# Toeplitz products in fp32 without a split, signs of w2 on VectorE, and a new order on all queues

### Which function is being tuned?

```python
def ternary(w):
    scale = max(mean(abs(w)), 1e-8)
    return clip(round(w / scale), -1, 1)

def ffn(x):                          # 128 -> 512 -> 128
    h = gelu(x @ ternary(W1).T + b1)
    return h @ ternary(W2).T + b2

def mixer(u):
    z = rmsnorm(u) @ in_proj.T       # 128 -> 384
    x2, x1, v = split(causal_conv3(z) + short_b)
    h = sum_s residues[:, s] * exp(log_poles[:, s] * t)
    xv = x1 * v
    y = (causal_long_conv(xv, h) + xv * D_skip) * x2
    y = y @ out_proj.T + u
    zm = rmsnorm(y)
    return y + (gelu(zm @ l1.T) * (zm @ l2.T)) @ l3.T

x = x + 0.5 * ffn(layernorm(x))
x = x + mixer(layernorm(x))
x = x + 0.5 * ffn(layernorm(x))
```

### Which lines change?

The Toeplitz products take `t_mat` and `xvT` in fp32, one product for each of the 32 in place of three. The splits of `xvT` on ScalarE, GpSimd and VectorE and the split of the impulse go away. The signs of w2 are computed on VectorE. A first activation of the Exp table stands near the start of ScalarE's queue, and the one at its end is gone. The order of the calls is new on TensorE, ScalarE, VectorE and GpSimd, and the numbers of `keep_warm` products differ. The diff, cut:

```diff
             def toeplitz():
                 pe.wait_ge(x2_stored, NB)
                 pe.wait_ge(t_placed, 16 * QUADS)
-                pe.wait_ge(xvT_split, NB)
-                pe.wait_ge(xvT_rest, NB - 1)
-                pe.wait_ge(xvT_last, 1)
+                pe.wait_ge(xvT_done, PIECES)
                 for n in range(C):
-                    for part, rhs in ((0, xvT_hi), (0, xvT_lo), (1, xvT_hi)):
-                        pe.matmul(ps_y[:, n, :], tm_parts[:, n, :, part], rhs[:, n, :],
-                                  start=n % NM == 0 and part == 0 and rhs is xvT_hi, stop=False, skip_group_check=True)
+                    pe.matmul(ps_y[:, n, :], t_mat[:, n, :], xvT[:, n, :], start=n % NM == 0, stop=False,
+                              skip_group_check=True)
...
             keep_warm(ps_x2, 10)
             spread_poles()
-            keep_warm(ps_x2, 5)
+            keep_warm(ps_x2, 6)
             ffn_transpose(0)
-            keep_warm(ps_x2, 3)
             total(0)
             keep_warm(ps_x2, 7)
+            ffn_up(0, 0)
             total(1)
-            ffn_up(0, 0)
             ffn_transpose(1)
             ffn_up(0, 1)
             keep_warm(ps_x2, 7)
-            down_first(0, 0)
             ffn_up(1, 0)
             ffn_up(1, 1)
+            down_first(0, 0)
             ffn_transpose(2)
...
             carried(1)
+            add_u(1)
             add_u(0)
-            add_u(1)
             keep_warm(ps_x1, 3)
             project_out(0)
-            keep_warm(ps_x1, 1)
             project_out(1)
+            keep_warm(ps_x1, 5)
             project_out(2)
-            keep_warm(ps_x1, 11)
+            project_out(3)
+            keep_warm(ps_x2, 5)
             z_transpose(0)
             z_transpose(1)
-            project_out(3)
             project_out(4)
...
             act.wait_ge(consts, 1)
             clear_taps(0)
+            warm_table(0, ACT.Exp)
             clear_taps(1)
             clear_taps(2)
+            decays()
             clear_taps(3)
-            clear_taps(4)
-            decays()
             q_powers()
-            clear_taps(5)
-            clear_taps(6)
+            v_powers()
             weight_sum(0)
             ffn_split_hi(0)
-            v_powers()
-            clear_taps(7)
+            warm_table(1, ACT.Gelu)
             weight_sum(1)
-            warm_table(1, ACT.Gelu)
+            clear_taps(4)
             ffn_gelu(0, 0)
             ffn_gelu(0, 1)
             ffn_split_hi(1)
             ffn_gelu(0, 2)
             ffn_gelu(0, 3)
+            clear_taps(5)
             ffn_gelu(1, 0)
...
             ffn_gelu(7, 3)
-            warm_table(0, ACT.Exp)
...
+            spread_decays()
             ffn_norm(0)
-            spread_decays()
-            signs()
+            signs(0)
             row_stats(FFN1, 1)
+            threshold(0)
             aggregate(FFN1, 1)
-            threshold(0)
             ternary_w1(0)
-            ternary_w1(1)
             ffn_split_lo(0)
             ffn_norm(1)
+            ternary_w1(1)
+            signs(1)
             threshold(1)
             row_stats(FFN1, 2)
+            row_stats(FFN1, 3)
+            aggregate(FFN1, 2)
+            ffn_split_lo(1)
             ternary_w2()
-            aggregate(FFN1, 2)
-            row_stats(FFN1, 3)
-            ffn_split_lo(1)
             aggregate(FFN1, 3)
             ffn_norm(2)
+            ffn_split_lo(2)
             ffn_norm(3)
-            ffn_split_lo(2)
...
+            pool.memset(brow[:], 0.0).then_inc(brow_zeroed, 1)
             pool.memset(q_mat[:], 0.0).then_inc(q_zeroed, 1)
...
             inverse_root(FFN1, 1)
-            signs_w2()
-            pool.memset(brow[:], 0.0).then_inc(brow_zeroed, 1)
-            q_low()
             bias_second()
             bias_first()
             inverse_root(FFN1, 2)
             inverse_root(FFN1, 3)
+            q_low()
             mixer_weights()
             state_inputs()
```

More of the change, by code:

```diff
@@ L105, in macaron_core @@
         q_all, q_pairs = sb("q_all", [P, NM, C]), sb("q_pairs", [P, NM, C])
-        h_cols, h_rows = sb("h_cols", [P, C]), sb("h_rows", [P, C])
+        h_cols = sb("h_cols", [P, C])
         impulse = sb("impulse", [P, HW])
@@ L112, in parts @@
             return t.bitcast(F16).rearrange("p n (t h) -> p n t h", h=2)
-        imp_parts = impulse[:, :].bitcast(F16).rearrange("p (t h) -> p t h", h=2)
-        q_parts, qm_parts, tm_parts = parts(q_pairs[:, :, :]), parts(q_mat[:, :, :]), parts(t_mat[:, :, :])
+        q_parts, qm_parts = parts(q_pairs[:, :, :]), parts(q_mat[:, :, :])
         FFN1, MIX, FFN2 = range(3)
@@ L131, in macaron_core @@
         xv = sb("xv", [P, L])
-        xvT, xvT_hi, xvT_lo = sb("xvT", [P, C, NC]), sb("xvT_hi", [P, C, NC], F16), sb("xvT_lo", [P, C, NC], F16)
+        xvT = sb("xvT", [P, C, NC])
         x2_raw, x2T = sb("x2_raw", [P, K - 1 + L]), sb("x2T", [P, L])
@@ L171, in macaron_core @@
         (q_args, q_exp, q_ready, v_exp, v_ready, decay_exp, decay_ready, h_summed, h_turned,
-         skip_added, impulse_ready) = (
+         impulse_ready) = (
             sem("q_args"), sem("q_exp"), sem("q_ready"), sem("v_exp"),
             sem("v_ready"), sem("decay_exp"), sem("decay_ready"), sem("h_summed"), sem("h_turned"),
-            sem("skip_added"), sem("impulse_ready"))
+            sem("impulse_ready"))
         (ffn1_stat, ffn1_rstd, ffn2_stat, ffn2_rstd) = (
@@ L186, in macaron_core @@
             sem("ln_rstd"), sem("mix_normed"), sem("mix_T"), sem("mix_hi"), sem("mix_lo"))
-        (v_mm, x1_mm, x2_mm, v_copied, xv_done, xvT_done, xvT_split, xvT_rest, xvT_last, x2_stored, x2_tap, x2_second, x2_done) = (
-            sem("v_mm"), sem("x1_mm"), sem("x2_mm"), sem("v_copied"), sem("xv_done"), sem("xvT_done"),
-            sem("xvT_split"), sem("xvT_rest"), sem("xvT_last"), sem("x2_stored"), sem("x2_tap"), sem("x2_second"), sem("x2_done"))
+        (v_mm, x1_mm, x2_mm, v_copied, xv_done, xvT_done, x2_stored, x2_tap, x2_second, x2_done) = (
+            sem("v_mm"), sem("x1_mm"), sem("x2_mm"), sem("v_copied"), sem("xv_done"), sem("xvT_done"), sem("x2_stored"), sem("x2_tap"), sem("x2_second"), sem("x2_done"))
         (state_mm, scanned, state_split, state_rest, conv_mm) = (
@@ L632, in _ @@
             ffn_up(2, 0)
-            ffn_transpose(3)
             ffn_up(2, 1)
             down_first(1, 0)
+            ffn_transpose(3)
             down_last(1, 0)
@@ L650, in _ @@
             v_hi(0)
+            v_lo(0)
             mix_transpose(1)
-            v_lo(0)
             x1_hi(0)
@@ L655, in _ @@
             v_hi(1)
+            v_lo(1)
             mix_transpose(2)
-            v_lo(1)
             x1_hi(1)
@@ L660, in _ @@
             v_hi(2)
+            mix_transpose(3)
             v_lo(2)
-            mix_transpose(3)
             x1_hi(2)
@@ L697, in _ @@
             gate_up(1, 1)
-            gate_up(1, 2)
             z_transpose(3)
             gate_down(0)
+            gate_up(1, 2)
+            z_transpose(4)
             gate_up(2, 0)
-            z_transpose(4)
             gate_up(2, 1)
@@ L707, in _ @@
             gate_up(3, 1)
+            ffn_transpose(4)
             gate_up(3, 2)
-            ffn_transpose(4)
             gate_down(2)
             ffn_up(4, 0)
+            ffn_up(4, 1)
             ffn_transpose(5)
-            ffn_up(4, 1)
             gate_down(3)
@@ L723, in _ @@
             down2_split(4, 1, 0)
+            down2_split(4, 1, 1)
             ffn_up(6, 0)
             ffn_up(6, 1)
-            down2_split(4, 1, 1)
             down2_wide(5, 0)
-            down2_split(4, 1, 2)
             ffn_transpose(7)
             down2_split(5, 0, 0)
+            down2_split(4, 1, 2)
             down2_split(5, 0, 1)
@@ L827, in store_x2 @@
                 act.activation(x2_raw[:, cols(i, K - 1)], x2_slot(i), ACT.Copy).then_inc(x2_stored, 1)
[L829 to L832, removed]
             def last_tap(h):
@@ L895, in _ @@
             ffn_gelu(0, 3)
+            clear_taps(5)
             ffn_gelu(1, 0)
-            ffn_split_hi(2)
             ffn_gelu(1, 1)
             ffn_gelu(1, 2)
+            ffn_split_hi(2)
+            clear_taps(6)
             ffn_gelu(1, 3)
+            clear_taps(7)
             ffn_gelu(2, 0)
-            ffn_split_hi(3)
             ffn_gelu(2, 1)
             ffn_gelu(2, 2)
+            ffn_split_hi(3)
             ffn_gelu(2, 3)
@@ L911, in _ @@
             warm_table(2, ACT.Gelu_apprx_tanh)
+            copy_v(0)
             mix_split_hi(1)
-            copy_v(0)
             mix_norm(2)
+            copy_v(1)
+            mix_split_hi(2)
             mix_norm(3)
-            mix_split_hi(2)
-            copy_v(1)
-            split_xvT(0)
             input_norm(0)
             input_norm(1)
+            mix_split_hi(3)
+            copy_v(2)
             input_norm(2)
-            copy_v(2)
-            mix_split_hi(3)
-            split_xvT(1)
             input_norm(3)
@@ L930, in _ @@
```

(109 more changed lines are left out.)

### What did one profiled run look like?

The page is one execution under the profiler, slowest core; times in us unless marked ns, Lnnn a source line. Parts: engine busy times, 40 slices in busy tenths (PEclk is TensorE's granted clock), DMA queues, the critical chain, the costliest instruction groups (busy, mean ns, idle before and its releaser), DMA issues.

```text
span 76.0 us, 2162 instructions; the slowest of 8 cores (74.9 to 76.0 us)
## 1 busy us (share of the span) xinstructions
PE 69.5 (92%) x782; PEld 59.8 (79%) x782; DVE 60.4 (79%) x191; ACT 50.8 (67%) x131; POOL 43.8 (58%) x67
## 2 busy tenths in 40 slices
PE   3997999499999999999999999999999999987970
PEld 2624777497989998998898887999999997865960
DVE  4947997886998759677599689888997899879750
ACT  3999899067554769999980045495326896765960
POOL 5779299999999948790300034059233059677600
PEclk9999999999999999999999999999999999999999
DMA  0485992032128325900000000000000000000422
GB/s 13 101 207 196 402 317 105 17 55 35 25 37 94 46 42 91 155 0 0 0 9 0 9 0 0 0 0 9 0 0 4 0 0 0 0 9 0 138 75 63
DMA packets 12678, 4.29 MB, mean 56 GB/s; under 512 B 10998, under 2 KB 11896, under 8 KB 12668
## 3 DMA queue, kind: packets, MB, share of 16 engines
q1 hardware_dynamic: 12660, 4.15, 22.4%
q10 hardware_dynamic: 8, 0.01, 0.1%
HBM read 3.07 MB, written 0.56 MB: 48 GB/s over the span
## 4 chain that ended last, share of the span: by engine, by line
PE 59%; POOL 12%; DVE 12%; issue 5%; ACT 5%; DMA 4%; SPq 1%; ACTq 0%; POOLq 0%
PE bank L420 8%; DMA small_in<-smalls 4%; PE bank L358 4%; PE bank L609 4%; PE bank L597 3%; PE bank L595 3%; PE bank L596 3%; POOL rstd L1401 3%; PE banks L531 3%; PE bank L463 3%; PE bank L469 3%; PE bank L464 3%; PE bank L572 3%; DVE xn L1021 3%; PE bank L519 3%
## 5 line engine op out<-in xcount | busy, mean ns | idle before, releaser
L420 PE MATMUL bank<-w_wide,h 128*128 128x128 f32 x84 | 12.6, 286 | 0.0
L801 ACT ACTIVATE h<-banks,small_in 128x256 f32<-128x256 f32 x23 | 9.6, 482 | 4.3 <-PE banks L399 4.3
L1401 POOL TENSOR_TENSOR rstd<-mv,mhalf 128x2 f32<-128x2 f32 x12 | 8.6, 715 | 6.6 <-DVE mv L1015 6.4
L420 PEld LDWEIGHTS bank<-w_wide,h 128*128 128x128 f32 x84 | 10.7, 192 | 0.1
L363 PE MATMUL bank<-ones_h 128*128 128x256 f16 x47 | 9.1, 349 | 1.3 <-DVE ones_h L1236 1.3
L1410 POOL TENSOR_TENSOR r_z<-z_ss,mhalf 128x2 f32<-128x2 f32 x4 | 3.0, 748 | 12.0 <-ACT sq L856 12.0
L363 PEld LDWEIGHTS bank<-ones_h 128*128 128x128 f16 x47 | 5.6, 125 | 4.2 <-issue 1.5
L872 ACT ACTIVATE g<-bank 112x256 f32<-112x256 f32 x12 | 4.6, 384 | 6.1 <-PE bank L597 6.1
L1021 DVE TENSOR_SCALAR xn<-xres,mv,rstd 128x128 f32<-128x128 f32 x16 | 6.3, 434 | 2.2 <-POOL rstd L1401 2.2
L595 PE MATMUL bank<-zT_hi,l_hi 128*112 128x256 f16 x24 | 6.5, 273 | 0.0
L597 PE MATMUL bank<-zT_hi,l_lo 128*112 128x256 f16 x24 | 6.5, 273 | 0.0
(11 more groups left out here) (169 smaller groups left out, 211.5 us busy)
## 6 DMA issues: line engine op xcount, KB each, us to landing
mlpw<-mlp_w SPq DMA_DIRECT2D x1, 592.0 KB, 7.7
mixw<-mix_w SPq DMA_DIRECT2D x1, 576.0 KB, 6.5
t_mat<-impulse_dram SPq DMA_DIRECT2D x4, 128.0 KB, 4.0
out<-xres SPq DMA_DIRECT2D x3, 128.0 KB, 2.1
xres<-x SPq DMA_DIRECT2D x2, 128.0 KB, 2.8
w_raw<-w1t SPq DMA_DIRECT2D x1, 256.0 KB, 3.3
w_raw<-w2t SPq DMA_DIRECT2D x1, 256.0 KB, 5.7
res_rows<-residue_rows SPq DMA_DIRECT2D x1, 256.0 KB, 5.8
```

Of the source, the lines that this page charges most:

```text
L420: mm = pe.matmul(o, h32[:, n % 2, f, cut], w2_wide[:, f, :], start=False, stop=last and f == fs[-1])
L801: act.activation(h32[:, n % 2, f, :], ps, ACT.Gelu, bias=bias, scale=2.0).then_inc(gelu_done, 1)
L1401: pool.tensor_tensor(rstd[:, which, span(i)], mv[:, which, span(i), 1], mhalf[:, span(i)], ALU.pow)\
```

### How long did it take before?

| | |
|---|---|
| median of 3 runs | 77.92 us (77.7 to 78.56) |
| profiled execution, its own time | 77.79 us |
| span of its slowest core | 76.0 us (cores 74.9 to 76.0) |
| TensorE matmul busy | 69.5 us, 92% |
| VectorE busy | 60.4 us, 79% |
| ScalarE busy | 50.8 us, 67% |
| GpSimd busy | 43.8 us, 58% |
| chain that ended last, by engine | PE 59%, POOL 12%, DVE 12%, issue 5%, ACT 5%, DMA 4% |
| mean granted TensorE clock | 1.0 on all cores |

### What was expected?

The prediction took TensorE to bound the kernel from about 14.4 to 59 us. Its terms, -1.2 (earlier start) + 0.7 (Toeplitz products) - 0.2 (warm-up products), sum to -0.7 us, or 77.2 us, range 76.2 to 78.4.

### What happened to the run time?

Run time went up by 11.7%.

The changed kernel takes 86.96 us (median of 5 runs, 86.29 to 88.03) against 77.70 us before; the ratio is 1.117, with a 95% interval of 1.111 to 1.122. The change makes the kernel 9.3 us slower. The profiled execution took 86.84 us; the span of its slowest core, core 2, is 85.0 us (all cores 82.3 to 85.0), and the mean granted clock of TensorE is 0.92 to 0.94 on all eight cores, where it was 1.0.

The account below looks back on a forecast made before the run.

Parts of the forecast that it names:

- the price of one fp32 product: Toeplitz products: 64 fp32 records at 50 ns, 3.2 us in place of 2.50 us in fp16, so plus 0.7 us.
- The row taken as the price: State products before the change: 32 in fp32, 64 records in 1.99 us, 31 ns each, stationary tiles half as wide.
- The clock was held constant: TensorE's two long busy stretches: read at full granted clock, with no term for a fall.
- The lead of the new order: Kernel start: TensorE's dense stretch begins 1.2 us earlier, a lead that dense work downstream keeps.
- Two warm-up products fewer around the projection: Around the projection: warm-up products fall from 15 to 13, at 0.11 us each, minus 0.2 us.
- The dense stretch that makes TensorE's work count: About 14.4 to 59 us: TensorE has next to no gap, so the stretch's beginning and the work it holds count.
- The way to a slower kernel: Weight loads double with width, plus 1.5 us, and reordered queues lose the lead: 79.2 us; slower by over 1% 0.18.

### Why was the prediction wrong?

The prediction was 77.2 us, a little faster, with a range of 76.2 to 78.4; the kernel takes 86.96 us. The main cause is the stage of the Toeplitz products: 12.0 us in fp32 against 2.5 us in fp16. The kernel before with these products alone in fp32, their splits gone and its old order kept, takes 87.4 us against 77.7.

- **The step that failed was the price of one fp32 product.** The prediction took the 32 state products, fp32 with 64 stationary columns and 31 ns a record in the trace of before, scaled them for 128 columns to between 31 and 62 ns, took 50 ns, and added 0.7 us. The stage grew by 9.5 us. Two things were wrong in it.
- **The row taken as the price was an overlap of two.** The state products alternate between the two halves of the array's columns, and a load into one half passes while the other works. With the Toeplitz products cut in halves of 64 columns and the halves in turn, a record took 29 ns; with the same products, all of one half first, it took 57 ns (81.76 us in place of 78.90 for the kernel). So 57 ns was the price of a record of 64 columns, and 128 columns cost 112 ns, measured at full clock. That makes 64 x 112 ns = 7.2 us, 4.7 us more than fp16, not 0.7. The largest price weighed, 62 ns, was little over half of it.
- **The clock was held constant.** The prediction read a granted clock of 1.00 in the stretches of before and carried it over, with no term for a fall. It fell to 0.5 (1.2 GHz) 2 us into the fp32 products on the slowest core, with TensorE busy all the time, and a record went from 112 to 213 ns: 4.8 us more in the stage. The clock was back 3.6 us behind it; the stretch up to the first gate product grew by 0.4 us, which may be the half clock's or the new order's. With one fp16 product of 256 columns, its result unused, behind each Toeplitz product the clock stayed at 1.00 and the kernel took 83.1 us, 3.8 us less. The section on the clock gate of the Trainium skill, TensorE: Matmul & The Clock Gate, says that the gate follows how busy the array has lately been and knows two levels, 1.2 and 2.4 GHz; the trace agrees on the levels (0.50 and 1.00), but the busy share of the profile read 100% while the clock fell, so here that share is not what the gate follows.
- **The lead of the new order was about right in size on the core that was read, and wrong in its worth.** The prediction said 1.2 us, from the signs of w2 leaving GpSimd and from up products put ahead; the Toeplitz products did begin 1.5 us earlier on the slowest cores of the two traces, and the signs took 0.41 us on VectorE, as said. But the latest of the eight cores began its state products at 36.2 us, against 36.4 before: 0.2 us earlier. The new order with fp16 products, which is quick on five cores (74.1 to 75.0 us), takes 79.3 us against 77.7: on three cores TensorE ran early products at half the rate for longer, the first down product started as late as 15.7 us, and the slowest core sets the time. The old order hid that half rate behind the wait for the bias rows. The new order also waits 0.6 us longer for VectorE near the end, on all eight cores (1.20 us in place of 0.56), and on some cores of some executions the clock then falls to half for 3.4 us. Such a core has a mean clock of 0.978; in seven executions of the kernel before, run beside them, no core was under 0.998.
- **Two warm-up products fewer around the projection, -0.2 us:** too small to be told apart in any run.
- **The dense stretch that makes TensorE's work count was read rightly.** The 9.5 us of the stage came through to the span nearly whole: with 0.4 and 0.6 us behind it, less the lead of 1.5, they make the 9.0 us by which the spans differ.
- **The way to a slower kernel** that the prediction weighed had the right mechanism, loads that grow with the width and a lead lost in the reordered queues, and stopped at plus 1.5 us for the loads and 79.2 us for the kernel, since it too scaled the overlapped row and left out the clock.

A nearer price stood in the trace of the kernel before. Its down products are fp32 with 128 stationary columns; eight of their records start within 0.95 us, 119 ns each at full clock, where fp16 products of the same 128 by 128 by 128 start about 55 ns apart:

```profile
18.86 1.11 PE L420 MATMUL bank<-w_wide,h 128*128 128x128 f32 x8
19.81 0.22 PE L414 MATMUL bank<-b_rows,ones_h 128*128 128x128 f16 x1
```

They stream 128 columns and not 32, so the row is no exact price; but 64 x 119 ns = 7.6 us (an estimate from it) is close to the 7.2 us that the loads cost at full clock.

### What carries over to other kernels?

Before the time of a row is scaled, see whether its calls overlap: some 30 ns between records of 64 columns that alternate between two halves of the array was half of the 57 ns that one takes by itself, and a record of 128 columns paid both halves, 112 ns. Count weight loads, not products, when few columns stream over each set of weights: here three fp16 products at 26 ns each beat one fp32 product of two records at 112 ns each, and if fp32 is wanted, 32 pairs of calls of 64 columns, the halves in turn, took 3.9 us where 32 calls of 128 took 12. When a stage's weight loads take nearly all of its time, ask whether the clock will hold: it fell in one such stage here and held in another. And read the spans and early starts of all cores, since one late core of eight takes away what the others gain, and a wait that is taken away may have hidden another.

### What was not expected of the hardware?

- The granted clock fell to 0.5 while the profile showed TensorE busy without a gap: 10.10 of 10.10 us at 0.50. A full busy share with the weight loads full as well (10.08 us) can be an array that waits for weights. Full loads alone do not bring the fall: with the products cut in halves of 64 columns, one half behind the other, the rows were as full for 7.4 us and the clock stayed at 1.00.
- Added work sped the kernel up: one fp16 product of 256 columns behind each two fp32 records cost about 0.03 us each (0.25 us for the three against 0.22 for the two alone at full clock) and saved 3.8 us in all.
- The small fp16 products that carry the states over hardly felt the half clock: 96 of them took 1.40 us at 0.50 against 1.5 us before at 1.00.
- In the first 9 to 15 us the views of the granted clock print 1.00, but the traces hold no record of the clock there, and products of 256 columns start 0.21 us apart, later 0.11. How long that lasts differs between the cores of one execution: with the new order and fp16 products the first record of full clock begins at 9.0 us on one core and at 15.6 on another, and seven warm-up products near 11 to 13 us took 0.93 us on some cores and 1.70 on others.
